# Decoder block on one core: expert weights and x turned in fp32, embeddings split during the cross phase, cross groups reordered

### What is the reference?

```python
q = jnp.einsum('btd,ed->bte', hidden_states, W_q)
sim = jnp.einsum('pbthn,hkpn->pbthk', q, keys)
scores_xy, idx_xy = jax.lax.top_k(sim, K)                    # K = 8 of 64 keys, 4 heads
all_scores = (sx[..., :, None] + sy[..., None, :]).reshape(b, t, h, K * K)
scores, pk = jax.lax.top_k(all_scores, K)
indices = jnp.take_along_axis(all_idx, pk, axis=-1)
de = down_embed[indices]                                     # 2048 experts
ue = up_embed[indices]
w = jax.nn.silu(jnp.einsum('btd,bthkd->bthk', hidden_states, de) * jax.nn.softmax(scores, axis=-1))
experts_states = jnp.einsum('bthk,bthkd->btd', w, ue)
dense = jnp.einsum('bti,di->btd', jax.nn.silu(jnp.einsum('btd,id->bti', hidden_states, W_up)), W_down)
return dense + experts_states
```

### Which lines change?

The cross phase splits two pieces per batch in place of one: the 16 of the dense weights, then 8 of the down and 8 of the up embeddings, all stored as parts in `w_late_parts`. The expert phase loads the embeddings' parts from there and splits only `w_query`. In the expert phase x and the expert weights are turned as they are, in fp32 (four 128x128 turns in place of eight of fp16 parts); ScalarE then writes the high part out of the bank, and VectorE the low part out of the same bank. The tiles `x_parts` and `w_parts` are gone. VectorE's low part of the weights comes behind the second half of the masks and belongs to the quarter two back. In the cross phase the groups stand in another order, and y's low part comes ahead of the maxima. The identity is set up first.

```diff
-        groups = [(0, "k", 1, 0), (0, "k", 1, 1), (1, "k", 1, 2), (1, "xt", 1, 0), (2, "k", 1, 3), (2, "xt", 1, 1),
-                  (3, "q", 1, 0), (3, "v", 1, 0), (4, "o", -1, 0), (4, "q", 1, 1), (5, "o", -1, 1), (5, "v", 1, 1),
-                  (6, "q", 1, 2), (7, "q", 1, 3)]
+        groups = [(0, "q", 0, 2), (0, "q", 0, 3), (1, "k", 1, 0), (1, "xt", 1, 0), (2, "k", 1, 1), (2, "xt", 1, 1),
+                  (3, "v", 1, 0), (3, "k", 1, 2), (4, "o", -1, 0), (4, "k", 1, 3), (5, "o", -1, 1), (5, "v", 1, 1),
+                  (6, "q", 1, 0), (7, "q", 1, 1)]
...
             def step(b, p, first, last):
                 if not first:
-                    store_piece(b - 1)
-                sp.dma_start(piece[:], args["w_ffn"][b]).then_inc(piece_loaded, 16)
+                    store_piece(2 * b - 1)
+                load_piece(2 * b)
                 if not last:
                     load_x(b + 1)
                     if not (isinstance(b, int) and b == B - 2):
                         load_ctx(b + 2)
+                store_piece(2 * b)
+                load_piece(2 * b + 1)
...
-                    if s == 4:
-                        act.wait_ge(piece_loaded, 16 * (b + 1))
-                        if not is_zero(b):
-                            act.wait_ge(piece_stored, 16 * b)
+                    if s in (1, 4):
+                        act.wait_ge(piece_loaded, 16 * (2 * b + s // 4 + 1))
+                        if s == 4 or not is_zero(b):
+                            act.wait_ge(piece_stored, 16 * (2 * b + s // 4))
                         nc.scalar.activation(piece_parts[:, 0], piece[:], ACT.Copy, scale=W_SCALE).then_inc(piece_hi, 1)
...
-                    maxima(b, p, s)
                     if s == 3 and not first:
                         low_y(b - 1, 1)
                     if s == 7:
                         low_y(b, 0)
+                    maxima(b, p, s)
...
-            for n in range(EARLY, len(pieces)):
-                load_piece(n)
+            for n in range(2 * 2):
+                load_late(n)
...
                 if kind == "xt":
-                    pe.wait_ge(x_lo, TT * b + i + 1)
-                    bank = bank[:].bitcast(F16)
-                    for c in range(2 * KD):
-                        mm = nc.tensor.transpose(bank[:, c * P:(c + 1) * P],
-                                                 x_parts[:, i, c // KD, (c % KD) * P:(c % KD + 1) * P], ident[:])
+                    pe.wait_ge(x_loaded, 16 * (b + 1))
+                    for c in range(KD):
+                        mm = nc.tensor.transpose(bank[:, c * P:(c + 1) * P], x_in[:, i, c * P:(c + 1) * P], ident[:])
...
-                    pe.wait_ge(w_lo, QS * b + i + 1)
-                    bank = bank[:].bitcast(F16)
-                    for c in range(2 * QT):
-                        mm = nc.tensor.transpose(bank[:, c * P:(c + 1) * P],
-                                                 w_parts[:, i % 2, c // QT, (c % QT) * P:(c % QT + 1) * P], ident[:])
+                    pe.wait_ge(w_ready, QS * b + i + 1)
+                    for c in range(QT):
+                        mm = nc.tensor.transpose(bank[:, c * P:(c + 1) * P], w_tok[:, i % 2, c * P:(c + 1) * P], ident[:])
...
-                    ins = nc.scalar.copy(w_exp[:, i % 2].rearrange("p h c t -> p (h c t)"), bank[:].bitcast(F16))
+                    nc.scalar.activation(w_exp[:, i % 2, 0].rearrange("p c t -> p (c t)"), bank[:], ACT.Copy,
+                                         scale=X_SCALE).then_inc(w_hi, 1)
+                    return
...
-            def low_x(b, i):
+            def low_x(b, p, i):
                 dve.wait_ge(x_hi, TT * b + i + 1)
-                nc.vector.scalar_tensor_tensor(out=x_parts[:, i, 1], in0=x_in[:, i], scalar=X_SCALE, in1=x_parts[:, i, 0],
-                                               op0=ALU.mult, op1=ALU.subtract).then_inc(x_lo, 1)
+                ts = slice(i * P, (i + 1) * P)
+                nc.vector.scalar_tensor_tensor(out=x_t[:, p, 1, :, ts], in0=turn_ps[:].rearrange("p (c t) -> p c t", c=KD),
+                                               scalar=X_SCALE, in1=x_t[:, p, 0, :, ts], op0=ALU.mult,
+                                               op1=ALU.subtract).then_inc(emptied["xt"], 1)
...
             def low_w(b, i):
                 dve.wait_ge(w_hi, QS * b + i + 1)
-                nc.vector.scalar_tensor_tensor(out=w_parts[:, i % 2, 1], in0=w_tok[:, i % 2], scalar=X_SCALE,
-                                               in1=w_parts[:, i % 2, 0], op0=ALU.mult, op1=ALU.subtract).then_inc(w_lo, 1)
+                nc.vector.scalar_tensor_tensor(out=w_exp[:, i % 2, 1].rearrange("p c t -> p (c t)"), in0=turn_ps[:],
+                                               scalar=X_SCALE, in1=w_exp[:, i % 2, 0].rearrange("p c t -> p (c t)"),
+                                               op0=ALU.mult, op1=ALU.subtract).then_inc(emptied["wt"], 1)
...
                     keep_half(b, p, s, 0)
                     low_hid(b, s)
-                    if s >= 1:
-                        low_w(b, s - 1)
+                    keep_half(b, p, s, 1)
+                    if s >= 2:
+                        low_w(b, s - 2)
                     elif not first:
-                        low_w(b - 1, QS - 1)
-                    keep_half(b, p, s, 1)
+                        low_w(b - 1, QS + s - 2)
                     weigh_quarter(b, p, s)
...
                     if s < 3:
-                        choose(s + 1, b, p, 1)
+                        choose(s + 1, b, p, 1, s == 0 and not last)
...
-                    if s in (3, 4) and not last and not (isinstance(b, int) and b == B - 2):
-                        low_x(b + 2, s - 3)
+                    if s == 0 and not last:
+                        low_x(b + 1, 1 - p, 1)
```

More of the change, by code:

```diff
@@ L835, in store, with load_piece, store_piece @@
                 sp.dma_start(args["x2"][b], x_res[:]).then_inc(x2_stored, 16)
-            def store_piece(b):
-                sp.wait_ge(piece_lo, b + 1)
-                sp.dma_start(args["w_ffn_parts"][b], piece_parts[:]).then_inc(piece_stored, 16)
+            def load_piece(n):
+                sp.dma_start(piece[:], args["w_late"][n]).then_inc(piece_loaded, 16)
+            def store_piece(n):
+                sp.wait_ge(piece_lo, n + 1)
+                sp.dma_start(args["w_late_parts"][n], piece_parts[:]).then_inc(piece_stored, 16)
             def step(b, p, first, last):
                 if not first:
-                    store_piece(b - 1)
-                sp.dma_start(piece[:], args["w_ffn"][b]).then_inc(piece_loaded, 16)
+                    store_piece(2 * b - 1)
+                load_piece(2 * b)
                 if not last:
@@ L854, in _ @@
             steps(sp, step)
-            store_piece(B - 1)
+            store_piece(2 * B - 1)
             store(B - 1)
             sp.wait_ge(x2_stored, 16 * B)
-            sp.wait_ge(piece_stored, 16 * B)
+            sp.wait_ge(piece_stored, 16 * 2 * B)
         @block.tensor
@@ L1149, in step @@
                         normalise(b - 1)
-                    if s == 5:
-                        dve.wait_ge(piece_hi, b + 1)
+                    if s in (2, 5):
+                        dve.wait_ge(piece_hi, 2 * b + s // 5 + 1)
                         nc.vector.scalar_tensor_tensor(out=piece_parts[:, 1], in0=piece[:], scalar=W_SCALE,
@@ L1242, in expert_phase @@
         w_ffn = sb("w_ffn", [P, 2, 2, 2, 2 * D], F16)
-        ident = sb("f_ident", [P, P], F16)
+        ident = sb("f_ident", [P, P])
         iota = sb("iota", [P, NK])
@@ L1250, in expert_phase @@
         x_res = sb("f_x_res", [P, TT, D])
-        x_parts = sb("f_x_parts", [P, TT, 2, D], F16)
         x_t = sb("f_x_t", [P, 2, 2, KD, L], F16)
@@ L1278, in expert_phase @@
         w_tok = sb("w_tok", [P, 2, QE])
-        w_parts = sb("w_parts", [P, 2, 2, QE], F16)
         w_exp = sb("w_exp", [P, 2, 2, QT, P], F16)
@@ L1289, in expert_phase @@
         turn_ps = ps("f_turn_ps", [P, D])
-        stage_loaded = [sem(f"stage_loaded{i}") for i in range(4)]
-        stage_hi, stage_lo, x_hi, x_lo, hid_ready, hid_lo, w_hi, w_lo = (
-            sem(f"f_{n}") for n in ("stage_hi", "stage_lo", "x_hi", "x_lo", "hid_ready", "hid_lo", "w_hi", "w_lo"))
+        w_staged, late_loaded = sem("w_staged"), [sem("down_loaded"), sem("up_loaded")]
+        stage_hi, stage_lo, x_hi, hid_ready, hid_lo, w_hi = (
+            sem(f"f_{n}") for n in ("stage_hi", "stage_lo", "x_hi", "hid_ready", "hid_lo", "w_hi"))
         w_loaded, x_loaded, res_loaded, out_stored, set_up = (
@@ L1376, in expert_phase @@
         PICK, PICK_DIFF, PICK_E = 14, 7, 13
[L1380 to L1387, removed]
+        late = [(args["w_late_parts"][2 * UP + 8 * k + 4 * n:2 * UP + 8 * k + 4 * n + 4],
+                 to[:].rearrange("p h c n -> p h (c n)")[:, :, 4096 * n:4096 * (n + 1)])
+                for k, to in enumerate((down_t, up_e)) for n in range(2)]
         block = ctx.enter_context(nc.Block())
```

(89 more changed lines are left out.)

### What does the profiler show before the change?

How to read it: one execution, slowest core, us unless ns; L and a number is a source line. 1 busy time by engine, 2 the same in 40 slices (tenths; PEclk the granted TensorE clock), 3 DMA queues, 4 the chain that set the end, 5 groups by cost and what they waited for, 6 DMA issues and landing times. The chain is left out here.

```text
span 4797.7 us, 73001 instructions
## 1 busy us (share of the span) xinstructions
PE 4158.3 (87%) x25600; PEld 2795.7 (58%) x25600; DVE 4116.8 (86%) x5612; ACT 2526.6 (53%) x4854; POOL 3280.6 (68%) x1560
## 2 busy tenths in 40 slices
PE   4889989888989998589999966899998989998898
PEld 3666666666666666456666643555555555555554
DVE  4999999999999998656666668999899999999996
ACT  3666666666666666445555543444444444444443
POOL 2999999999999999523333334666666666666665
PEclk8999999999999999899999988999999999999999
DMA  2111111111111111112121231222222222222221
GB/s 103 45 49 49 50 49 50 49 50 49 50 49 50 49 45 45 71 36 76 54 80 54 76 126 64 82 84 87 86 91 88 84 93 84 84 91 86 84 80 66
DMA packets 88996, 328.25 MB, mean 68 GB/s; under 512 B 9538, under 2 KB 10306, under 8 KB 86340
## 3 DMA queue, kind: packets, MB, share of 16 engines
q1 hardware_dynamic: 88644, 323.38, 19.6%
HBM read 289.27 MB, written 34.08 MB: 67 GB/s over the span
## 5 line engine op out<-in xcount | busy, mean ns | idle before, releaser
L621 POOL TENSOR_TENSOR h<-u,b_all 128x1024 f32<-128x1024 f32 x512 | 1196.8, 2363 | 12.4 <-PE y_acc L328 12.4
L437 ACT ACTIVATE decay<-delta,a_neg 128x256 f32<-128x256 f32 x2048 | 853.2, 463 | 650.4 <-DVE h L552 521.5
L328 PE MATMUL y_acc<-h,ident 128*128 128x256 f32 x4096 | 990.9, 393 | 126.5 <-POOL h L630 85.8
L328 PEld LDWEIGHTS y_acc<-h,ident 128*128 128x128 f32 x4096 | 787.3, 196 | 292.0 <-POOL h L630 100.1
L545 DVE TENSOR_TENSOR_SCAN decay<-decay,h 128x1024 f32<-128x1024 f32 x320 | 731.0, 2284 | 26.3 <-ACT decay L437 26.3
L1980 POOL TENSOR_TENSOR act_w<-act_w 128x1024 f32<-128x1024 f32 x128 | 315.7, 2466 | 621.3 <-ACT act_w L1635 621.3
L1184 POOL TENSOR_TENSOR e<-e,inv 128x1024 f32<-128x1024 f32 x128 | 242.3, 1893 | 528.9 <-DVE inv L1064 528.9
L630 POOL TENSOR_TENSOR h<-h,c_all 128x1024 f32<-128x1024 f32 x192 | 465.6, 2425 | 82.0 <-DVE h L545 81.8
L1970 POOL TENSOR_TENSOR ex<-exp_xy 128x2048 f32<-128x2048 f32 x128 | 487.5, 3809 | 1.2 <-issue 1.2
L40 PE MATMUL front<-x_t,w_in 128*128 128x256 f16 x3072 | 385.7, 286 | 107.2 <-DVE conv L497 61.8
L545 DVE TENSOR_TENSOR_SCAN h<-decay,h 128x1024 f32<-128x1024 f32 x192 | 438.2, 2282 | 31.6 <-ACT decay L437 30.8
(11 more groups left out here) (200 smaller groups left out, 7143.1 us busy)
## 6 DMA issues: line engine op xcount, KB each, us to landing
w_ffn<-w_ffn_parts SPq DMA_DIRECT2D x128, 1024.0 KB, 5.0
b_all<-bc SPq DMA_DIRECT2D x64, 512.0 KB, 3.8
c_all<-bc SPq DMA_DIRECT2D x64, 512.0 KB, 4.7
x_stage<-in_x_t SPq DMA_DIRECT2D x16, 512.0 KB, 5.5
x_tok<-in_x_tok SPq DMA_DIRECT2D x16, 512.0 KB, 3.5
x<-x_tok SPq DMA_DIRECT2D x16, 512.0 KB, 2.7
ctx_t<-in_ctx_t SPq DMA_DIRECT2D x16, 512.0 KB, 6.0
x_in<-x SPq DMA_DIRECT2D x16, 512.0 KB, 5.4
```

The costliest lines, as they stand in the source:

```text
L328: mm = nc.tensor.matmul(y_acc[m // 2 % 2][:, m % 2, :], ident[:], h[:, h_slot(p, unit), s, :], start=False, stop=(unit % 8 == 7 and s == H ...
L437: last = nc.scalar.activation(decay[unit % NDECAY][:, s, :], delta[:, p, m, :], ACT.Exp, scale=a_neg[:, m, s0 + s:s0 + s + 1])
L621: nc.gpsimd.tensor_tensor(h[:, h_slot(p, unit)], ub, b_all[:, s0:s0 + HS, :], ALU.mult).then_inc(bu_ready, 1)
```

### How fast was the old version?

| | |
|---|---|
| median of 3 runs | 4791.78 us (4786.3 to 4792.28) |
| the profiled execution, its own time | 4799.56 us |
| its span | 4797.7 us |
| PE / DVE busy | 4158.3 us (87%) / 4116.8 us (86%) |
| POOL / ACT busy | 3280.6 us (68%) / 2526.6 us (53%) |
| mean granted TensorE clock | 0.955 |

### Faster or slower?

The edit saved 4.6% of the run time.

| | before | after |
|---|---|---|
| median of 4 runs | 4792.03 us (4786.3 to 4795.06) | 4567.96 us (4562.28 to 4573.08) |
| ratio, 95% interval | | 0.9535 [0.9523, 0.9547] |
| span of the profiled execution | 4797.7 us | 4566.9 us |

The change takes 224 us off, 4.7%. The forecast was 4637 us with a range down to 4570 us: the direction is right, the gain was forecast a third too small.

The account below looks back on a forecast made before the run. VectorE was taken to set the expert stage's pace with TensorE close behind, its waiting capping the gain. 4792 - 125 (expert stage) - 20 (ahead of it) - 10 (cross phase) = 4637 us, between 4570 and 4715 us.

Parts of the forecast that it names:

- The cap on the gain: Expert stage: VectorE saves 1.3 us a quarter, capped by TensorE's waiting; 1.0 us reaches the end, 125 us over 128 quarters.
- the term that it put at nothing: Expert stage, TensorE's work: it pays nothing, as eight fp16 turns took 0.61 us and four fp32 turns 0.60 us.
- The cross phase: Cross phase: an order in which TensorE waits less for y's low part, 14.1 us in 11 waits; 10 us gained.
- The way into the expert phase: Ahead of the expert stage: with one piece of weights left for VectorE to split, about 20 us gained.
- the stretch that the forecast read as splits of weights: Ahead of the expert stage: VectorE splits weights from 2858.03 us and first ranks at 2898.17 us.
- The second split per batch in the cross phase: Cross phase: one more split per batch on ScalarE and VectorE, neither of them full there.
- The feared way to a slower kernel: Expert stage: TensorE stands 2 us at each of 128 turns, 1.0 us lost, about 4900 us; slower had chance 0.05.

### Why the gain came, and was larger than forecast

**The main cause.** In the expert stage VectorE set the pace, and its low part of the expert weights, a 128x512 instruction with its operands in SBUF, took 1966 ns. Read from the turned bank in PSUM it takes 682 ns. With this one operand put back into SBUF, and all else of the change kept, the kernel took 4724.93 us against 4567.96 us, and the expert stage 1864.4 us against 1711.2 us with the whole change and 1867.5 us without it. So this instruction's length is worth 153 to 157 us of the 224 us. The new place of the low part in VectorE's list, the dropped ScalarE copy and x's shorter low part bought 3 us without the short instruction, which is within the scatter of a profile. The extra time was a wait for GpSimd: with the operand in SBUF, the 107 of 128 that began while a long GpSimd instruction ran ended 0.55 us after that one, and the other 21 took 0.69 us or less. The Trainium skill, page "SBUF — State Buffer", section "SBUF: two separate sides", says that VectorE and GpSimd share a port pair that one of them holds for a whole instruction, and that a VectorE instruction with two SBUF inputs is among those that need it while a GpSimd instruction reads SBUF. By that rule reading the value from PSUM takes the instruction out of the contention, and the trace agrees: with the PSUM operand all 128 instances lie between 678 and 692 ns, though 92 of them began beside a long GpSimd instruction.

**The cap on the gain: the step that failed first.** The forecast took 1.3 us off VectorE in each quarter, held TensorE's waiting, 1.3 us, to be the most that could be won, and let 1.0 us reach the end: 125 us over 128 quarters (the product is 128 us). The expert stage gave 156 us, 1.22 us a quarter. The mechanism was right and the size was not: TensorE's idle time fell by 0.89 us a quarter, close to the forecast, but its busy time fell as well, by 0.33 us. Some 0.19 us of that is the granted clock, which rose from 0.984 to 0.997, and 0.04 us the turns of the weights; 0.10 us isn't resolved. Before, a wait of 2.65 us was followed by twelve matmuls that took 4.04 us at a mean clock of 0.68, where 2.75 us is their time at 1.00. Such a wait of TensorE cost itself and the slower work behind it, and the sum counted only the wait: the term that it put at nothing is TensorE's busy time. That there is a cap held: with the four turns of the weights made twice, 0.44 us more work for TensorE in each quarter, the kernel took 4612.43 us, 44 us or 0.35 us a quarter more. TensorE, not VectorE, sets most of the pace now, 96% busy.

**The cross phase: the step that failed worst.** It was put at 10 us, all from y's low part coming earlier. The phase and its head gave 42 us (38.1 and 3.7). With the order of the groups alone put back the kernel took 4612.31 us, 44 us more; the phase and its head were then 39 us longer in the profile. With only y's low part put back behind the maxima it took 4576.65 us, 9 us more, with overlapping intervals. So the order of the groups is the cause, and the forecast had priced it by the wait for y's low part alone. In the old order the first keys of the next batch stand at the head of a batch and wait for the context's low part, made in the last slot of the batch before: 1.35 to 1.5 us in each of seven waits over 2100 to 2650 us before, and 2.70 us with y's low part early. In the new order two queries, whose operands are long ready, stand there. That wait was in the trace of before, 9.7 us in that window, and wasn't priced. Over 2100 to 2650 us the clock was 0.96 before and 0.98 after. The other part is stops of TensorE where the loop over the batches jumps back: five of 3.3 to 5.1 us before, five of 4.0 to 5.5 us with the groups back, two of 5.3 us after. In each of the 16 stops of the six traces the branch of the loop took 3.4 to 5.5 us while one or two 16 KB transfers of the DMA queue marked "instruction" began; at the 14 jumps back without a stop it took 0.21 to 0.24 us without such a transfer. That fits a wait for its own instructions, which no run tried by itself. Why the new order has fewer stops isn't shown.

**The way into the expert phase** was put at 20 us and gave 23.0 us: only one piece of weights is split there, and the rest comes from DRAM as parts. VectorE's first ranking then waits for the similarities and not for eight further splits. (Of the stretch that the forecast read as splits of weights, from 2858.03 us on, the first 1.3 us are x's low part.) This part wasn't tried by itself.

**The costs.** The second split per batch in the cross phase shows in no sum, though it wasn't tried by itself: over 2100 to 2650 us after, VectorE was busy 412.69 us and ScalarE 315.57 us of 550 us. The fp32 turns cost TensorE nothing: four in fp32 take the 0.60 us that eight in fp16 took. The feared way to a slower kernel, TensorE standing for ScalarE's copy and VectorE's low part at every turn, didn't come: TensorE's waits for the turned bank in the stage add up to 4.9 us in 1000 us.

**A part that is no gain.** The Mamba phase, whose code isn't changed, was 8.6 us shorter in the profile after. In the four further kernels, with the same code, it ended between 2008.8 and 2010.0 us, against 2011.7 us before and 2003.1 us after. The cause isn't shown. The stages of the two profiles add up to 230.8 us, the medians to 224 us: the profiled execution of the kernel before took 4799.56 us, 7.5 us above its median, and that of the kernel after 0.8 us above its own.

### What carries over to other kernels?

Price a VectorE instruction by where its operands lie and by what GpSimd runs beside it: the same shape took 0.68 us out of PSUM and 2.0 us from SBUF, and the minimum of its group, 0.68 us, shows which part of the 2.0 us was waiting. A wait of TensorE is worth more than its length when slower matmuls follow it, so add what the same group takes at the lower clock. Where TensorE stops at a loop's jump back with no releaser named, look at the branch and at the DMA queue marked "instruction". In a list of groups through one bank, put at the head of a batch what has been ready longest; and price every wait there, not the one that the change is said to be about.

### What did the runs show that was not expected?

- The whole of the VectorE instruction waits: with its operand in SBUF its 128 instances lay between 680 and 3466 ns (median 2129 ns), out of PSUM between 678 and 692 ns.
- Four extra fp32 turns cost 0.34 us of the expert stage per quarter, 0.085 us each, less than their own 0.11 us (0.44 / 4). TensorE's idle time fell by only 0.04 us a quarter, from 0.50 to 0.46 us; the clock, 1.00 against 0.997, gives another 0.04 us.
- TensorE stops for 3.3 to 5.5 us where the loop over the batches jumps back, its branch takes that long, and transfers of the DMA queue marked "instruction" run: at one to five of the cross phase's five jumps, by kernel. In the Mamba and expert phases the branch took 3.3 to 4.1 us at all five jumps in all six traces.
